# Attention loop: the value products of two steps issued together at every even step

**Profile.** How to read it: one execution, slowest core, us unless ns; L and a number is a source line. 1 busy time by engine, 2 the same in 40 slices (tenths; PEclk the granted TensorE clock), 3 DMA queues, 4 the chain that set the end, 5 groups by cost and what they waited for, 6 DMA issues and landing times. The chain is left out here.

```text
span 761.7 us, 10672 instructions
## 1 busy us (share of the span) xinstructions
PE 675.9 (89%) x3148; PEld 296.9 (39%) x3148; DVE 459.1 (60%) x659; ACT 371.1 (49%) x767; POOL 240.6 (32%) x237
## 2 busy tenths in 40 slices
PE   2676875999999999899999999999889999999970
PEld 1333541223323223223223223335666646474750
DVE  6834789788888888768888883013323323434433
ACT  2471341577777777667777777862233320101000
POOL 7238123987777000000000000002223161717171
PEclk9898896799999999999999999999999999999995
DMA  8389423843706024051140600037999821306297
GB/s 261 143 219 217 113 75 79 143 144 102 206 16 107 7 48 66 3 91 23 34 80 1 112 1 2 1 64 191 279 262 286 252 87 35 117 25 114 32 93 83
DMA packets 77925, 80.22 MB, mean 105 GB/s; under 512 B 12217, under 2 KB 71508, under 8 KB 76146
## 3 DMA queue, kind: packets, MB, share of 16 engines
q1 hardware_dynamic: 70642, 66.70, 35.4%
q0 software_dynamic: 6144, 12.61, 9.3%
q10 hardware_dynamic: 1088, 0.26, 0.2%
HBM read 53.97 MB, written 29.36 MB: 109 GB/s over the span
## 5 line engine op out<-in xcount | busy, mean ns | idle before, releaser
L312 DVE TENSOR_REDUCE mx<-psum 128x1 f32<-128x1024 f32 x263 | 309.9, 1218 | 72.7 <-PE psum L297 71.8
L408 ACT ACTIVATE prob<-psum 128x512 f32<-128x512 f32 x512 | 265.3, 603 | 87.2 <-PE psum L373 84.9
L297 PE MATMUL psum<-k_mem,q_mem 96*128 96x512 bf16 x526 | 200.4, 396 | 23.2 <-DVE mx L312 14.6
L373 PE MATMUL psum<-q_mem,k_mem 98*128 98x512 bf16 x512 | 192.9, 386 | 2.9 <-issue 2.8
L397 PE MATMUL psum<-prob,v_stack 128*32 128x512 f32 x1024 | 138.5, 610 | 0.7 <-ACT prob L408 0.7
L373 PEld LDWEIGHTS psum<-q_mem,k_mem 98*128 98x128 bf16 x512 | 48.9, 98 | 160.7 <-ACT prob L408 115.7
L1135 POOL COPY k_mem<-wide 128x1024 f32<-128x1024 f32 x8 | 8.3, 1035 | 274.7 <-DMA wide<-k_mem 274.7
L202 PE MATMUL psum<-xfT,sw_gu 128*118 128x512 f32 (+2 forms) x208 | 86.6, 561 | 3.1 <-DVE mx L312 1.2
L1144 POOL DMA_INDIRECT q_mem<-slot_y,slot x64 | 64.9, 1014 | 70.3 <-DVE res L1287 49.0
L297 PEld LDWEIGHTS psum<-k_mem,q_mem 96*128 96x128 bf16 x526 | 51.4, 101 | 81.2 <-DVE mx L312 27.1
L1248 DVE TENSOR_TENSOR prob<-k_mem,psum 118x512 f32<-118x512 f32 (+1 forms) x24 | 16.4, 687 | 94.5 <-ACT k_mem L1178 94.5
(11 more groups left out here) (155 smaller groups left out, 544.0 us busy)
## 6 DMA issues: line engine op xcount, KB each, us to landing
k_mem<-k_parts SPq DMA_DIRECT2D x54, 128.0 KB, 7.3
q_mem<-in_L_ffn_w_gate_dram SPq DMA_DIRECT2D x16, 352.0 KB, 4.1
q_mem<-in_L_ffn_w_up_dram SPq DMA_DIRECT2D x16, 352.0 KB, 4.9
q_mem<-in_L_ffn_w_down_dram SPq DMA_DIRECT2D x16, 352.0 KB
v_stack<-v_wide SPq DMA_DIRECT2D x9, 512.0 KB, 9.6
slot_x<-prob SPq DMA_DIRECT2D x8, 512.0 KB
v_wide<-v_stack SPq DMA_DIRECT2D x16, 256.0 KB, 3.5
q_mem<-slot_x SPq DMA_DIRECT2D x16, 256.0 KB, 3.6
```

The costliest lines, as they stand in the source:

```text
L297: ins = pe.matmul(psum[:, bank + kh, :], q_stack[0:SROWS, mod % 3, j, P * qt:P * (qt + 1)], k_stack[0:SROWS, mod % 3, j, N * kh:N * (kh + ...
L312: dve.tensor_reduce(mx[:, w:w + 1], pair, AX.X, ALU.max).then_inc(mbank_free, 1)
L373: pe.matmul(psum[:, 4 + (off + u) % SBANKS, :], k_stack[0:KROWS, buf, j, P * kt:P * (kt + 1)], q_stack[0:KROWS, buf, j, N * qh:N * (qh + 1 ...
L408: act.activation(prob[:, (off * STEPS + s) % 3, j, :], psum[:, 4 + (off + u) % SBANKS, :], ACT.Exp, scale=SCALE).then_inc(exp_done, 1)
```

**Starting point.**

| what | value |
|---|---|
| median of 3 runs | 766.68 us (764.89 to 769.17) |
| the profiled execution, span | 761.7 us |
| TensorE busy | 675.9 us, 89% |
| VectorE busy | 459.1 us, 60% |
| ScalarE busy | 371.1 us, 49% |
| GpSimd busy | 240.6 us, 32% |

**Reference program.**

```python
# 2 batches x 16 heads, 1024 positions, head size 16
q = _holo_linear(hidden_states, basis_q, phase_q, amp_q)   # k and v in the same way
scores = jnp.einsum('bhqd,bhkd->bhqk', q, k) * scale
attn = jax.nn.softmax(scores, axis=-1)
out = jnp.einsum('bhqk,bhkd->bhqd', attn, v)
...
x = x + attention(xn) + feed_forward(xn)    # 32 experts, top 4, and a shared expert
```

**Change tried.** The value products of a step are no longer issued in the step that follows. In every even step, at the same place as before, TensorE issues the products of the two steps before it, one set right behind the other; odd steps have none. After the last group both remaining sets are issued.

```diff
@@ pe_group, in the loop over steps s and heads j
                 if uses:
                     uses.pop(0)()
-                if j == av_at(peel) and not (peel == "first" and s == 0):
+                if j == av_at(peel) and s % 2 == 0 and not (peel == "first" and s == 0):
+                    av_step(pe, G, off, s - 2, peel)
                     av_step(pe, G, off, s - 1, peel)
@@ behind the groups
             groups(pe, lambda *a: pe_group(pe, *a))
+            av_step(pe, GROUPS - 1, (GROUPS - 1) % 3, STEPS - 2, "last")
             av_step(pe, GROUPS - 1, (GROUPS - 1) % 3, STEPS - 1, "last")
```

**After the run.** New time over old: 1.0317, so slower.

The changed kernel takes 791.55 us, the median of 4 runs (788.56 to 792.73), against 765.78 us before (median of 4 runs on the same chip). The ratio is 1.0317, with a 95% interval of 1.0278 to 1.0356: slower, by about 26 us. The profiled execution has a span of 789.4 us, 27.7 us longer than the one before.

A forecast was written before the change was run, and what follows sets the result against it. It took TensorE as the engine with the least room, held by two pairs of maxima banks; 25 + 4 + 1 = 30 us of loss, less a little for evacuations in new gaps, gave 795 us, range 782 to 806.

The forecast's parts named there:

- the fourth maximum of a burst: Attention loop: it waits for the second reduction, 3.44 us after the restart; value products start at 4.28, end about 6.15.
- What batching saves: Attention groups, TensorE: one or two turns between matmul shapes saved, about 0.1 to 0.25 us per pair of steps.
- The rival of ScalarE: Rival in the short-reductions experiment: long value-product block starves ScalarE, whose late restart sets the period; near 6.1 us, 791 us.
- The term that was mis-sized: the last group: Last group, no reductions: ScalarE sets the period, longer block adds idle time; 0.55 us for 8 pairs, 4 us.
- the 1 us for the final products: End of the last group: the final value products add 1 us.
- 25 us for the first seven groups: Attention loop with reductions: bank wait and longer block cost 0.45 us for each of 56 pairs, 25 us.
- The strongest way to the other side: Attention loop: reductions overlap the block, bank wait never binds, turns save 64 times 0.2 us; 754 us; faster given 0.06.

**Why the prediction was right.**

**The main cause: a burst of sixteen short matmuls overruns the two pairs of banks of the row maxima.** In the changed kernel TensorE issues the value products of two steps together, and sixteen short matmuls stand in front of them. Eight of these fill pairs of PSUM banks that VectorE reduces to row maxima, and there are only two such pairs. In two steps VectorE has four reductions to make, 4.62 us in a row, and they begin only 1.1 us after TensorE restarts behind the last value products. TensorE could start the next value products about 3.6 us after the restart if no pair of banks held it. It must wait twice for a pair of banks, 0.39 and 0.25 us, and then issues 1.86 us of value products, during which VectorE runs dry. The forecast named this wait, with the fourth maximum of a burst free to start only when the second reduction ends. It put the start of the value products at 4.28 us after the restart and the period of two steps at about 6.15; the trace of the changed kernel shows 4.25 and 6.11. With the reductions cut to half their columns the period was 5.45 us in most pairs and 5.52 in the mean, and the kernel took 756.0 us, against 791.55 with full ones: 35.5 us less. Between the first exponential and the last copy of the profiled executions it was 31.9 us less. The same cut in the old order, where a reduction falls beside each block of value products, changed 766.68 to 762.63 us only, and left the period of a step at 2.85 us.

The Trainium skill says in Perfetto Trace Analysis, Matmuls, that independent matmul groups should rotate through different PSUM banks so that one's evacuation overlaps the next one's matmuls. Both orders rotate through the two pairs. The traces show the overlap whole in the old order, 5.70 us for two steps without a wait for a bank, and cut short in the new one, 6.11 us with waits of 0.39 and 0.25 us.

**What batching saves.** The forecast gave 0.1 to 0.25 us per pair of steps. With short reductions the paired order takes 5.45 us against 5.70 in a pair without a copy of a half group. That is 0.25 us, of which the block of value products is 0.15 (1.85 against twice 1.00). Over whole half groups it is 0.20 us per pair (22.07 against 22.86 us for four). This saving is real, and the paired kernel with short reductions, at 756.04 us, is faster than the old order with the same reductions, at 762.63; with full reductions the saving is smaller than the 0.64 us of waits. The Trainium skill names, in TensorEngine Tiling (Array Packing), Key Properties, a drain of TensorE at each change of tiling mode; the paired order has half as many changes and, with short reductions, is shorter by the time told here, and no run separates the drain from other costs of a turn.

**The rival of ScalarE.** ScalarE waits 1.80 us for each burst, the longest wait in the loop, but it has spare time: 4.31 us of work in 6.11. When each exponential covered half its columns, a half group took 24.43 us and not 24.42, and the kernel 786.9 us. The last group, which has no reductions, became 4.05 us shorter; the median of the kernel fell by 4.7 us.

**The term that was mis-sized: the last group.** The forecast added 0.55 us for each of 8 pairs and 1 us for the final products, 5 us in all; the trace shows 2.5 us, and the same 2.5 us when only the last group was paired (the kernel took 768.3 us against 766.68, which is within the scatter of the runs). The cause was named rightly: three banks of scores cannot feed ScalarE through the longer block. Its idle time is 1.19 us for two steps and not twice 0.34, 0.51 us more. But eight exponentials in a row take 4.03 us and not twice 2.06, a gain of 0.09 us that the forecast left out. So the period of two steps is 5.22 us against 4.80, and the 0.55 us per pair measured 0.42. Over the 7 full pairs that is 2.9 us, and the end of the group gave about 0.4 us back: the 1 us for the final products did not show.

**The sum.** The forecast had 25 us for the first seven groups and 5 for the last. Between the first exponential and the last copy of the attention the trace has 22.4 and 2.5 us. The first difference is the gain in the period: 0.39 us per pair over whole half groups and not 0.45, 3.4 us less over 56 pairs. The period was 6.11 and not 6.15 us, and the old order, with its copies, takes 5.71 us for two steps in the mean and not 5.70. A turn of the loop that was 0.9 us slower, which was not in the forecast, went the other way. The second difference is the last group's. The measured time of 791.55 us is 3.5 us below the forecast of 795. The strongest way to the other side, that reductions would hide under the block of value products, did not come about: the fourth bank pair of a burst is needed before that block begins.

**What to carry to other kernels.**

When two streams share an engine and one of them feeds a consumer through a ring of buffers, the length of a burst counts as much as the sum of the work: compare the burst's time with the consumer's time for it, less the buffers that the ring holds. Here 4 reductions of 1.2 us met a burst of 3.6 us with two buffers, and batching the other stream cost 0.64 us of waits to save 0.20 to 0.25. ScalarE's idle time before each burst, the longest in the loop, was not the limit; which wait sits on the engine that sets the pace is read from a timeline, and a run that shortens the consumer settles it.

**What the runs showed of the hardware that was not expected.**

TensorE stands still where the loop over the groups turns. Before, the profile shows it idle for 2.81 us from about 321 us on; in the changed kernel the gap is 3.79 us. The profile shows no wait for another engine that ends it.

```profile
323.88 0.60 PE L373 MATMUL psum<-q_mem,k_mem 98*128 98x512 bf16 x1 [2.81 <-issue]
```

```profile
337.57 0.61 PE L373 MATMUL psum<-q_mem,k_mem 98*128 98x512 bf16 x1 [3.79 <-issue]
...
339.39 3.47 PE L398 MATMUL psum<-prob,v_stack 128*32 128x512 f32 x16
```

(The first row is of the kernel before, the others of the kernel after.) After the gap the granted clock is down. This is the view by stretches of the kernel after; the columns are the stretch, its length, the busy time and count of PE, PEld, DVE, ACT and POOL, then the granted clock, the DMA share and GB/s:

```profile
337.50:342.80 5.30, 5.23 (x21) 1.25 (x22) 1.22 (x1) 1.19 (x2) 0.00 (x0) 0.52 0.02 3
342.80:348.00 5.20, 5.02 (x32) 1.71 (x32) 4.13 (x4) 4.51 (x9) 0.00 (x0) 1.00 0.02 3
```

A clock of 0.52 is about the 1.2 GHz level. Short matmuls step at 0.43 us there and not 0.22, and the block of value products takes 3.40 us (339.38 to 342.78) and not 1.85. The half group with the turn takes 30.54 us in the changed kernel and 28.04 before, so the turn costs about 6.1 and 5.2 us; it was 7.3 us in the paired kernel with short reductions. The 0.9 us between the two kernels cannot be put down to the change: the gap was 3.17 us in the old order with short reductions and 3.08 us with only the last group paired, and there the two half groups around the turn took 6.6 and 6.3 us more than two others, with the same order on TensorE at that place as before. Why the gap differs is open. The Trainium skill says in Runtime: NRT & Kernel Launch, Instruction fetch mechanics, that a taken branch to a target outside the fetched pages has to wait for its page to be fetched; the gap stands where the loop branches, and no run here shows that it is this load.

Left open: why the old order with short reductions measured 4 us less in the median, when the rhythm of its profiled execution is that of before.
